# Chain chunks transferred among the last experts, own tokens first in the first normalization, and the shifts of the own scores on GpSimd

## The chip, the cores and the metric

One Trainium2 chip, the same program on 8 of its cores, each with a share of the tokens. The time is that of the device, in microseconds, of the slowest core. Engines are named as in the profile: PE is TensorE, DVE is VectorE, ACT is ScalarE, POOL is GpSimd, SP is SyncE (here it only issues transfers).

## The reference

Four sequences of 256 tokens of width 256, and a context of 64 columns per token, go through four residual stages. Cut to what matters:

```
x = x + L0_xattn(ctx, layernorm(x))   # (1-g)*adj + g*0.5*(A + A^T), A = sigmoid(sim) kept
                                      # where sim >= its row's 76th largest value
x = x + L0_ffn(layernorm(x))          # 16 experts, top 4 of the router, gate*sigmoid(1.702*gate)*(up+1)
x = x + L1_xattn(layernorm(x), ctx)   # 16 heads of 16, causal, keys and values from ctx
x = x + L1_ffn(layernorm(x))          # thought = last token's norm @ agg; four steps of
                                      # thought += gelu(norm(thought) @ d1) @ d2;
                                      # out = norm(x + sigmoid(x @ gate_w) * (thought @ bc_w))
```

## The kernel before

Two cores share a sequence. Each has 128 own tokens and, because the thought starts from it, the sequence's last token as a 129th column. Most tiles are therefore 128 x 129, with the model's width on the partitions. The program is written engine by engine; each engine runs its list in order and waits on semaphores.

**First normalization** (PE L424 to L458, DVE L1097 to L1118, POOL L990 to L998). `adj` is what the first stage adds. PE sums it with the residual into `x1t` (own tokens, a token per partition) in bank 6. DVE takes its statistics (L1099, L1100), POOL the power -1/2 of the variance (`x1_power`, L990), and DVE writes the normalized tokens `xnt` (L1111), which PE turns (L450) for ACT and DVE to copy to `xn`. The last token goes its own way: `last_cen` (L1097), `x1last` (L1104), two sums on PE (L437), three small DVE operations (L1107 to L1109), a second power, and its column of `xn` (L1113). POOL's `res0` (L998) is part of the residual. `keep_warm` (L345) issues matmuls of 128 x 512 whose result nobody reads. The router's logits (L458) and the first expert follow.

**Experts** (PE `gate_up` and `down`, ACT `gates` and `swishes`, DVE `ups`, `scored` and `products`). Iteration `e` runs `gate_up(e)` and `down(e - 3)`. Three experts (1 to 3) are split in two float16 halves; their raw weights are staged in the slots of experts 11 to 13, so SP issues each of these once a third of POOL's work (`w_lo`) is done. The weights of what follows, the chain, come as 13 chunks of 128 x 512 (256 KB) through 4 stage buffers. `chunk(i)` splits one, the high part on ACT (L866), the low part on DVE (L1166), at the iteration that `FIRST_CHUNK` gives. SP issues chunks 0 to 3 early, then all experts, then each further chunk as `chain_lo` says that its buffer is free.

**Attention and thought** (after `x2`, L1201). The table `orders()` gives, for each engine, the order in which it runs the steps of two chains: the own tokens' attention and the last token's chain. `scores` of 8 pairs of heads go to PSUM; `maxima(j)` takes the maxima of a pair on DVE (`mx`, L1329) and scales them into the exponential's bias (`nb`, L1330); `exps(j)` on ACT (L902) follows; `turn(j)` turns the result on PE (L618), and ACT (L911) and DVE (L1334) copy it in two halves; `values(j)` (L631) multiplies with the values. `turn` of a pair reuses the bank of another pair's scores, and so waits for its exponentials. The thought's steps are `last_*`, `aggregate`, `thought`, and four times `first` (PE L729 to L736), `variance`, `activations`, `gelu` (ACT L916) and `second`.

The lines that put a chunk in its iteration, and SP's loop:

```
if FIRST_CHUNK + i * (NE - 1 - FIRST_CHUNK) // NCHUNK == e:    # 5 5 6 7 8 8 9 10 11 11 12 13 14
    chunk(i)
...
for i in range(NSTAGE, NCHUNK):
    sp.wait_ge(chain_lo, i - NSTAGE + 1)
    sp.dma_start(...)
```

## Time and profile before

| | |
|---|---|
| time, median of 3 runs | 124.0 us (123.96 to 124.2) |
| the profiled execution | 124.28 us |
| its span, on the slowest core (core 3) | 122.5 us |
| spans of the eight cores, 0 to 7 | 120.2, 122.1, 120.3, 122.5, 122.2, 122.1, 120.5, 120.8 us |
| their mean granted clock | 0.885, 0.861, 0.846, 0.877, 0.860, 0.860, 0.886, 0.891 |
| busy on core 3: PE, DVE, ACT, POOL | 108.3, 88.1, 63.5, 32.8 us |
| moved by the transfers | 17.69 MB, most of it before 58 us |

### The profile page before, as it was taken

The page shows a single profiled execution, that of the slowest core. Times are in us where ns is not written, and L with a number is a line of the kernel's source. Part 1 is how long each engine was busy: PE and PEld are TensorE (multiplying, and loading weights), DVE is VectorE, ACT ScalarE, POOL GpSimd, SP SyncE. Part 2 cuts the span into 40 slices and gives each one's busy share as a digit, 9 for nine tenths or more (in the row PEclk, how much of TensorE's full clock was granted, in tenths as well). Part 3 has the DMA queues.
Part 4 walks back from the last instruction along what each step waited for, and adds up shares of the span by engine and source line. Part 5 has one row for each costly group of instructions (what it writes and reads, how often), then busy time and mean ns, then how long its engine had stood idle before and what let it go on. Part 6 is the DMA issues. An engine that isn't in the chain of part 4 may idle for free.

```text
span 122.5 us, 3014 instructions; the slowest of 8 cores (120.2 to 122.5 us)
## 1 busy us (share of the span) xinstructions
PE 108.3 (88%) x1146; PEld 87.2 (71%) x1146; DVE 88.1 (72%) x313; ACT 63.5 (52%) x147; POOL 32.8 (27%) x59
## 2 busy tenths in 40 slices
PE   6899999989999998995699999999889999778920
PEld 1367834869989998994699999764266999655600
DVE  0159999877576459963999774677999989777461
ACT  4106882949976787405866567202879842111200
POOL 4012799750732269700000000020001101105310
PEclk9999999999999999999999999999995555555555
DMA  2699999999999999981644000000000000000001
GB/s 63 104 215 296 324 311 315 358 309 365 321 313 336 310 337 337 338 276 41 171 105 157 3 0 0 0 5 0 0 5 0 0 8 0 5 0 5 0 0 43
DMA packets 5216, 17.69 MB, mean 144 GB/s; under 512 B 721, under 2 KB 1169, under 8 KB 5202
## 3 DMA queue, kind: packets, MB, share of 16 engines
q1 hardware_dynamic: 5202, 17.50, 46.4%
q8 instruction: 9, 0.15, 0.4%
q14 instruction: 5, 0.04, 0.1%
HBM read 17.37 MB, written 0.13 MB: 143 GB/s over the span
## 4 chain that ended last, share of the span: by engine, by line
PE 59%; DVE 16%; DMA 9%; issue 8%; POOL 3%; ACT 2%; POOLq 1%; DVEq 0%
PE bank L481 11%; DMA stage<-in_chain 9%; PE bank L345 8%; PE bank L499 8%; DVE mx L1329 4%; PE bank L478 4%; PE bank L618 3%; PE bank L729 2%; PE bank L736 2%; PE bank L376 2%; PE bank L389 2%; PE bank L631 2%; PE bank L392 1%; PE bank L677 1%; DVE chain L1166 1%
## 5 line engine op out<-in xcount | busy, mean ns | idle before, releaser
L481 PE MATMUL bank<-xn,slots 128*128 128x129 f32 x208 | 25.6, 276 | 0.0
L481 PEld LDWEIGHTS bank<-xn,slots 128*128 128x128 f32 x208 | 24.2, 191 | 0.0
L499 PE MATMUL bank<-h,slots 128*128 128x129 f32 x104 | 13.7, 279 | 3.1 <-DVE h L1161 3.1
L829 ACT ACTIVATE g<-bank,gb 128x129 f32<-128x129 f32 x32 | 10.0, 363 | 10.3 <-PE bank L481 9.6
L499 PEld LDWEIGHTS bank<-h,slots 128*128 128x128 f32 x104 | 12.4, 191 | 3.8 <-DVE h L1161 3.8
L1166 DVE SCALAR_TENSOR_TENSOR chain<-stage,chain 128x512 f16<-128x512 f32 x13 | 9.8, 764 | 6.4 <-ACT chain L866 6.3
L345 PE MATMUL bank<-ones 128*128 128x512 f16 x32 | 11.8, 512 | 1.2 <-POOL mhalf L940 1.2
L1145 DVE TENSOR_SCALAR u<-bank,ub 128x129 f32<-128x129 f32 x32 | 9.6, 344 | 2.6 <-PE bank L481 2.5
L958 POOL TENSOR_TENSOR slots<-slots 128x512 f16<-128x512 f32 x9 | 10.2, 1163 | 3.8 <-DVE sc L1135 3.8
L866 ACT ACTIVATE chain<-stage 128x512 f16<-128x512 f32 x13 | 7.8, 616 | 4.2 <-DMA stage<-in_chain 4.2
L1027 POOL TENSOR_TENSOR crstd<-cvar,mhalf 128x1 f32<-128x1 f32 x5 | 2.7, 547 | 25.7 <-DVE cvar L1266 25.7
L1153 DVE SCALAR_TENSOR_TENSOR u<-u,scB 128x258 f32<-128x258 f32 x16 | 8.0, 507 | 0.9 <-ACT scB L859 0.8
L838 ACT ACTIVATE t<-g,limit 128x258 f32<-128x258 f32 x16 | 8.2, 512 | 0.4
L1006 POOL TENSOR_TENSOR rstd<-vare,mhalf 128x2 f32<-128x2 f32 x1 | 0.7, 715 | 28.5 <-DVE vare L1080 28.5
L345 PEld LDWEIGHTS bank<-ones 128*128 128x128 f16 x32 | 3.9, 129 | 5.4 <-issue 3.3
L902 ACT ACTIVATE slots<-bank,nb 128x256 f32<-128x256 f32 x16 | 6.6, 471 | 1.7 <-DVE nb L1330 1.7
L618 PE MATMUL bank<-pack,slots 128*128 128x128 f32 x32 | 7.5, 396 | 0.0
L1161 DVE TENSOR_TENSOR h<-t,u 128x258 f32<-128x258 f32 x16 | 7.4, 465 | 0.0
L1058 DVE MAX8 top<-scB 128x8 f32<-128x256 f32 x18 | 6.8, 422 | 0.0
L1062 DVE MATCH_REPLACE8 scB<-top,scB 128x256 f32<-128x256 f32 x16 | 6.5, 418 | 0.0
L911 ACT ACTIVATE slots<-bank 128x512 f16<-128x512 f32 x8 | 4.6, 592 | 3.1 <-PE bank L618 3.1
L1329 DVE TENSOR_REDUCE mx<-bank 128x2 f32<-128x512 f32 x8 | 5.5, 682 | 0.3 <-PE bank L602 0.3
(287 smaller groups left out, 216.5 us busy)
## 6 DMA issues: line engine op xcount, KB each, us to landing
slots<-in_experts SPq DMA_DIRECT2D x16, 768.0 KB, 18.6
stage<-in_chain SPq DMA_DIRECT2D x13, 256.0 KB, 8.3
pack<-in_pack SPq DMA_DIRECT2D x1, 604.0 KB, 9.0
late<-in_late SPq DMA_DIRECT2D x1, 256.0 KB
xT<-in_xT SPq DMA_DIRECT2D x1, 129.0 KB, 2.3
wkv<-in_wkv SPq DMA_DIRECT2D x1, 128.0 KB, 3.5
xtok<-in_xtok SPq DMA_DIRECT2D x1, 128.0 KB, 8.9
out_x<-slots SPq DMA_DIRECT2D x1, 128.0 KB, 1.7
```

The costliest lines, as they stand in the source:

```text
L345: pe.matmul(b[:, :], ones16[:, :], ones16[:, :].unsqueeze(1).broadcast_to([P, 4, P]), start=True, stop=True)
L481: mm = pe.matmul(o, w32(e, which, kt, m), xn[:, kt, :], start=(kt == 0), stop=(kt == KT - 1))
L499: mm = pe.matmul(o, w32(e, 2, kt, m), h[:, e % RING, kt, :], start=False, stop=(last and m == kt == KT - 1))
L618: mm = pe.transpose(turn_bank(j)[:, c:c + P], pr[:, hd, kt * P:(kt + 1) * P], ident)
L829: act.activation(g[:, e % RING, m, :], bank[e % 2][:, m * TC:(m + 1) * TC], ACT.Relu, scale=-1 / WS if split(e) else -1.0, bias=gb[:, e, m ...
L838: act.activation(t[:, e % RING], g[:, e % RING], ACT.Gelu_apprx_sigmoid, scale=-1.0, bias=limit[:, :]).then_inc(swish_done, 1)
L866: act.activation(chain16[:, 0, c], stage_chunks[:, i % NSTAGE, :], ACT.Copy, scale=WS).then_inc(chain_hi, 1)
L958: ins = pool.tensor_tensor(w[:, WE + at:WE + at + third], split_stage(i)[:, at:at + third], w[:, at:at + third], ALU.subtract)
L1145: dve.tensor_scalar(u[:, e % RING, m, :], bank[2 + e % 2][:, m * TC:(m + 1) * TC], ub1[:, e, m:m + 1], scale * (1 + GLIM), ALU.add, ALU.mi ...
L1153: dve.scalar_tensor_tensor(u[:, e % RING], u[:, e % RING], scale * (1 - GLIM), over(scB[:, e, :]), ALU.max, ALU.mult).then_inc(u_scored, 1)
L1166: dve.scalar_tensor_tensor(chain16[:, 1, c], stage_chunks[:, i % NSTAGE, :], WS, chain16[:, 0, c], ALU.mult, ALU.subtract).then_inc(chain_ ...
L1329: link("dve", dve, dve.tensor_reduce(mx[:, two], pairs(scores_bank(j)[:, :], 2), AXX, ALU.max))
```

## The change

It has three parts.

**Chunks.** SP issues chunks 4 and 5 ahead of expert 14 and chunk 6 ahead of expert 15 (`CHUNKS_BEFORE`), each with its wait on `chain_lo`. `CHUNK_AT` writes the iterations out: chunk 6 moves from expert 9 to 10, chunk 9 from 11 to 12, chunk 10 stays at 12, and the others stay where they were.

**First normalization.** `warm_rounds(9, 10, 2)` goes. DVE makes `xnt` ahead of the last token's three operations, and the last token's column of `xn` behind the copy of the own tokens; that column gets a semaphore of its own (`xlast_ready`). PE multiplies the own tokens' logits first. POOL makes `res0` ahead of the two powers.

**Attention.** The scale and shift that make `nb` leave DVE for POOL (`shift`, eight times, semaphore `s_shift`), and the maximum no longer waits for its own step. The orders of all engines change: on PE `turn.0` comes ahead of `last_column`, `values.0` and `values.1` come earlier, `turn.7` later by one `values`; on ACT `turn.0` comes ahead of `exps.3`, and `turn.2` ahead of `exps.7`; on DVE `norm_constants` comes first, `turn.0` ahead of `last_x3`, and `maxima.4` and `maxima.7` change places with their neighbours.

```diff
@@ -46,7 +46,8 @@
 GROUPS = [range(0, FIRST_SPLIT)] + [range(i, min(NE, i + GROUP)) for i in range(FIRST_SPLIT, NE, GROUP)]
 VW = HD + 1
 PS = 1024.0
-FIRST_CHUNK = 5
+CHUNK_AT = (5, 5, 6, 7, 8, 8, 10, 10, 11, 12, 12, 13, 14)
+CHUNKS_BEFORE = {14: (4, 5), 15: (6,)}
 KEYS_AT = FIRST_SPLIT + NSPLIT + 1
 LAG = 3
 NSTAGE = 4
@@ -74,21 +75,22 @@
 
     text = {
         "pe": (
-            "own_spread masks.0 last_query own_q last_scores scores.0 masks.1 last_turn scores.1 last_values masks.2 last_column "
-            "turn.0 last_project scores.2 aggregate turn.1 turn.2 turn.3 first.0 values.0 turn.4 turn.5 second.0 turn.6 values.1 "
-            "first.1 values.2 turn.7 values.3 values.4 values.5 second.1 values.6 values.7 first.2 own_turn own_x3 second.2 first.3 "
+            "own_spread masks.0 last_query own_q last_scores scores.0 masks.1 last_turn scores.1 last_values turn.0 last_column "
+            "masks.2 last_project scores.2 aggregate turn.1 values.0 turn.2 turn.3 first.0 turn.4 values.1 turn.5 second.0 turn.6 "
+            "values.2 first.1 values.3 values.4 turn.7 values.5 second.1 values.6 values.7 first.2 own_turn own_x3 second.2 first.3 "
             "own_norm_turn gates second.3 broadcast "),
         "act": (
-            "own_q last_exps exps.0 exps.1 exps.2 exps.3 exps.4 exps.5 turn.0 exps.6 turn.1 exps.7 turn.2 gelu_table turn.3 gelu.0 "
+            "own_q last_exps exps.0 exps.1 exps.2 turn.0 exps.3 exps.4 exps.5 exps.6 turn.1 turn.2 exps.7 gelu_table turn.3 gelu.0 "
             "turn.4 turn.5 turn.6 turn.7 gelu.1 own_turn gelu.2 own_norm_turn gelu.3 gates "),
         "dve": (
-            "last_norm own_norm norm_constants last_query own_q last_max maxima.0 maxima.1 last_turn maxima.2 maxima.3 last_values "
-            "maxima.4 last_column maxima.5 last_x3 maxima.6 x3_variance maxima.7 aggregate thought turn.0 variance.0 turn.1 first.0 "
-            "activations.0 turn.2 gelu_low.0 turn.3 second.0 turn.4 variance.1 first.1 turn.5 activations.1 turn.6 gelu_low.1 "
-            "turn.7 second.1 attended variance.2 first.2 own_turn activations.2 gelu_low.2 own_x3 second.2 own_norm_out variance.3 "
-            "first.3 own_norm_turn activations.3 gelu_low.3 second.3 "),
+            "norm_constants last_norm own_norm last_query own_q last_max maxima.0 maxima.1 last_turn maxima.2 maxima.3 maxima.4 "
+            "last_values maxima.5 last_column turn.0 last_x3 maxima.6 x3_variance aggregate maxima.7 thought turn.1 variance.0 "
+            "first.0 activations.0 turn.2 gelu_low.0 turn.3 second.0 turn.4 variance.1 first.1 turn.5 activations.1 turn.6 "
+            "gelu_low.1 turn.7 second.1 attended variance.2 first.2 own_turn activations.2 gelu_low.2 own_x3 second.2 own_norm_out "
+            "variance.3 first.3 own_norm_turn activations.3 gelu_low.3 second.3 "),
         "pool": (
-            "power.1 power.2 power.3 power.4 own_power.0 power.5 x3_beta "),
+            "shift.0 shift.1 shift.2 shift.3 shift.4 shift.5 shift.6 power.1 shift.7 power.2 power.3 power.4 own_power.0 power.5 "
+            "x3_beta "),
     }
     return {engine: [(x.split(".")[0], [int(n) for n in x.split(".")[1:]]) for x in line.split()] for engine, line in text.items()}
 
@@ -235,9 +237,10 @@
...
+        s_shift = sem("s_shift")
@@ -324,15 +327,20 @@
             for i in range(NSTAGE):
                 sp.dma_start(stage_chunks[:, i, :], a["chain"][:, i * CHUNK:(i + 1) * CHUNK]).then_inc(in_chain[i], 16)
             expert(RAW_AT - 1)
+            def next_chunk(i):
+
+                sp.wait_ge(chain_lo, i - NSTAGE + 1)
+                sp.dma_start(stage_chunks[:, i % NSTAGE, :], a["chain"][:, i * CHUNK:(i + 1) * CHUNK]).then_inc(in_chain[i % NSTAGE], 16)
+
             for e in range(RAW_AT, NE):
                 if e < RAW_AT + NSPLIT:
 
                     sp.wait_ge(w_lo, e - RAW_AT + 1)
+                for i in CHUNKS_BEFORE.get(e, ()):
+                    next_chunk(i)
                 expert(e)
-            for i in range(NSTAGE, NCHUNK):
-
-                sp.wait_ge(chain_lo, i - NSTAGE + 1)
-                sp.dma_start(stage_chunks[:, i % NSTAGE, :], a["chain"][:, i * CHUNK:(i + 1) * CHUNK]).then_inc(in_chain[i % NSTAGE], 16)
+            for i in range(CHUNKS_BEFORE[NE - 1][-1] + 1, NCHUNK):
+                next_chunk(i)
             sp.wait_ge(fin_ready, 1)
             sp.dma_start(a["out"], out[:, :]).then_inc(out_done, 16)
             sp.wait_ge(out_done, 16)
@@ -417,9 +425,6 @@
             pe.wait_ge(res0t_ready, 1)
             x1t = bank[6][:, 0:D]
             pe.matmul(x1t, ident, res0t[:, :], start=True, stop=False)
-            warm_rounds(9, 10, 2)
-
-
             pe.wait_ge(adj_ready, 1)
             pe.matmul(x1t, ident, adj[:, 0, 1:1 + D], start=False, stop=False)
             pe.matmul(bank[6][:, 0:P], adj[:, 0, 1:1 + P], ident, start=False, stop=False)
@@ -452,8 +457,11 @@
             adjusted(1).then_inc(x1_mm, 1)
 
 
-            pe.wait_ge(ln_out, 3)
-            for i in range(2):
+            for i in (1, 0):
+                if i == 1:
+                    pe.wait_ge(ln_out, 2)
+                else:
+                    pe.wait_ge(xlast_ready, 1)
                 for kt in range(KT):
                     mm = pe.matmul(bank[6][:, i * NE:(i + 1) * NE], xn[:, kt, i:i + P], rw[:, kt, :], start=(kt == 0), stop=(kt == KT - 1))
             mm.then_inc(logit_mm, 1)
@@ -813,7 +821,8 @@
 
             act.wait_ge(xnt_mm, 1)
             act.activation(xn[:, 1, 1:TC], bank[3][:, 0:P], ACT.Copy).then_inc(ln_out, 1)
-            act.wait_ge(ln_out, 3)
+            act.wait_ge(ln_out, 2)
+            act.wait_ge(xlast_ready, 1)
             act.activation(xh[:, 0], xn[:, :, :], ACT.Copy).then_inc(xhi_ready, 1)
             act.wait_ge(kv_mm, 2)
             act.activation(val[:, :, 0:D], pairs(bank[1][:, :]), ACT.Copy).then_inc(kv_ready, 1)
@@ -879,7 +888,7 @@
                 if split(e - 2):
                     highs(e - 2)
                 for i in range(NCHUNK):
-                    if FIRST_CHUNK + i * (NE - 1 - FIRST_CHUNK) // NCHUNK == e:
+                    if CHUNK_AT[i] == e:
                         chunk(i)
 
 
@@ -897,7 +906,7 @@
                 act.activation(pl[:, :], bank[6][0:NH, 0:SEQ], ACT.Exp, scale=HD ** -0.5 / WS, bias=mxl[:, 1:2]).then_inc(last_exp, 1)
 
             def exps(j):
-                act.wait_ge(s_max, j + 1)
+                act.wait_ge(s_shift, j + 1)
                 for hd in (2 * j, 2 * j + 1):
                     act.activation(pr[:, hd, :], scores_bank(j)[:, hd % 2 * SEQ:(hd % 2 + 1) * SEQ], ACT.Exp, scale=HD ** -0.5 / WS,
                                    bias=nb[:, hd:hd + 1]).then_inc(p_exp, 1)
@@ -991,11 +1000,11 @@
 
             for n in range(3):
                 low_third(1, n)
-            x1_power(0)
-            x1_power(1)
             pool.wait_ge(cen0_ready, 1)
             pool.wait_ge(rs0_ready, 1)
             pool.tensor_tensor(res0[:, :, :], cen0[:, :, :], over(mean0[:, :]), ALU.mult).then_inc(res0_ready, 1)
+            x1_power(0)
+            x1_power(1)
 
             pool.wait_ge(sc_ready, 1)
             for n in range(3):
@@ -1037,7 +1046,13 @@
                 link("pool", pool, pool.tensor_scalar(x3b[:, :], x3[:, :], xmean[:, :], None, ALU.add))
                 pool.tensor_tensor(x3b[:, :], x3b[:, :], late[:, 1, :], ALU.add).then_inc(x3b_ready, 1)
 
-            run = {"power": chain_power, "own_power": own_power, "x3_beta": x3_beta}
+            def shift(j):
+
+                two = slice(2 * j, 2 * j + 2)
+                pool.wait_ge(s_max, j + 1)
+                pool.tensor_scalar(nb[:, two], mx[:, two], -HD ** -0.5 / WS, math.log(PS), ALU.mult, ALU.add).then_inc(s_shift, 1)
+
+            run = {"power": chain_power, "own_power": own_power, "shift": shift, "x3_beta": x3_beta}
             for name, args in run_order["pool"]:
                 run[name](*args)
             own_power(1)
@@ -1102,17 +1117,17 @@
             dve.wait_ge(x1last_mm, 1)
             dve.wait_ge(last_part, 1)
             dve.tensor_tensor(x1last[:, :, 0], last_cen[:, :], bank[5][:, 300:300 + KT], ALU.add).then_inc(x1last_ready, 1)
+            dve.wait_ge(x1rstd_ready, 1)
+            dve.tensor_scalar(xnt[:, :], bank[6][:, 0:D], x1mean[:, 0:1], x1rstd[:, 0:1], ALU.subtract, ALU.mult).then_inc(xnt_ready, 1)
             dve.wait_ge(x1stat_mm, 1)
             last_sum, last_square = bank[5][:, 305:306], bank[5][:, 304:305]
             link("dve", dve, dve.tensor_scalar(last_var[:, :], last_sum, last_sum, last_square, ALU.mult, ALU.subtract))
             dve.tensor_scalar(x1var[:, 1:2], last_var[:, :], -1.0 / D, EPS, ALU.mult, ALU.add).then_inc(x1var_ready, 1)
             link("dve", dve, dve.scalar_tensor_tensor(last_cen[:, :], last_sum.broadcast_to([P, KT]), -D ** -0.5, x1last[:, :, 0], ALU.mult, ALU.add))
-            dve.wait_ge(x1rstd_ready, 1)
-            dve.tensor_scalar(xnt[:, :], bank[6][:, 0:D], x1mean[:, 0:1], x1rstd[:, 0:1], ALU.subtract, ALU.mult).then_inc(xnt_ready, 1)
-            dve.wait_ge(x1rstd_ready, 2)
-            dve.tensor_scalar(xn[:, :, 0], last_cen[:, :], x1rstd[:, 1:2], None, ALU.mult).then_inc(ln_out, 1)
             dve.wait_ge(xnt_mm, 1)
             dve.tensor_copy(xn[:, 0, 1:TC], bank[7][:, 0:P]).then_inc(ln_out, 1)
+            dve.wait_ge(x1rstd_ready, 2)
+            dve.tensor_scalar(xn[:, :, 0], last_cen[:, :], x1rstd[:, 1:2], None, ALU.mult).then_inc(xlast_ready, 1)
             dve.wait_ge(x1_mm, 1)
             dve.wait_ge(res0_ready, 1)
             dve.tensor_tensor(x1[:, :, :], pairs(bank[4][:, 0:KT * TC]), res0[:, :, :], ALU.add).then_inc(x1_ready, 1)
@@ -1195,7 +1210,7 @@
                     for par in range(2):
                         keys_of((e - KEYS_AT - 2) // 2, par)
                 for i in range(NCHUNK):
-                    if FIRST_CHUNK + i * (NE - 1 - FIRST_CHUNK) // NCHUNK == e:
+                    if CHUNK_AT[i] == e:
                         chunk(i)
             dve.wait_ge(acc_mm, NE)
             dve.scalar_tensor_tensor(x2[:, :, :], pairs(bank[4][:, 0:KT * TC]), 1 / WS, x1[:, :, :], ALU.mult, ALU.add).then_inc(ln_x, 1)
@@ -1326,8 +1341,7 @@
 
                 two = slice(2 * j, 2 * j + 2)
                 dve.wait_ge(s_mm, j + 1)
-                link("dve", dve, dve.tensor_reduce(mx[:, two], pairs(scores_bank(j)[:, :], 2), AXX, ALU.max))
-                dve.tensor_scalar(nb[:, two], mx[:, two], -HD ** -0.5 / WS, math.log(PS), ALU.mult, ALU.add).then_inc(s_max, 1)
+                dve.tensor_reduce(mx[:, two], pairs(scores_bank(j)[:, :], 2), AXX, ALU.max).then_inc(s_max, 1)
 
             def lows_turned(j):
                 dve.wait_ge(phi_ready, j + 1)
```

On SP's queue, from the late constants to the output, `slots<-in_experts` is one expert (768 KB) and `stage<-in_chain` one chunk (256 KB). Before:

```order
L322 DMA late<-in_late 128x512
L323 DMA rows<-in_rows 1x512
L325 DMA stage<-in_chain 128x512 x4
L311 DMA slots<-in_experts 128x1536 x6
L335 DMA stage<-in_chain 128x512 x9
L337 DMA out_x<-slots 128x256
```

and now:

```order
L328 DMA stage<-in_chain 128x512 x4
L314 DMA slots<-in_experts 128x1536 x4
L333 DMA stage<-in_chain 128x512 x2
L314 DMA slots<-in_experts 128x1536
L333 DMA stage<-in_chain 128x512
L314 DMA slots<-in_experts 128x1536
L333 DMA stage<-in_chain 128x512 x6
L345 DMA out_x<-slots 128x256
```

Three of the nine late chunks moved in between the last three experts.

On DVE, in the first normalization, `xnt` and `xn` are the own tokens' and the last token's results. Before:

```order
L1104 TENSOR_TENSOR x1last<-last_cen,bank 128x2
L1107 TENSOR_SCALAR last_var<-bank 128x1
L1108 TENSOR_SCALAR x1var<-last_var 128x1
L1109 SCALAR_TENSOR_TENSOR last_cen<-bank,x1last 128x2
L1111 TENSOR_SCALAR xnt<-bank,x1mean,x1rstd 128x256
L1113 TENSOR_SCALAR xn<-last_cen,x1rstd 128x2
L1115 COPY xn<-bank 128x128
```

and now:

```order
L1119 TENSOR_TENSOR x1last<-last_cen,bank 128x2
L1121 TENSOR_SCALAR xnt<-bank,x1mean,x1rstd 128x256
L1124 TENSOR_SCALAR last_var<-bank 128x1
L1125 TENSOR_SCALAR x1var<-last_var 128x1
L1126 SCALAR_TENSOR_TENSOR last_cen<-bank,x1last 128x2
L1128 COPY xn<-bank 128x128
L1130 TENSOR_SCALAR xn<-last_cen,x1rstd 128x2
```

The wide `xnt` moved ahead of three narrow operations, and the last token's result behind the copy.

On ACT, from the own query to the second gelu's operand, `slots<-bank,nb` are exponentials (two for a pair of heads), `slots<-bank 128x512` are turned pairs and `ACT_TABLE_LOAD` brings the gelu's table. Before:

```order
L893 ACTIVATE q<-bank 128x256
L897 ACTIVATE pl<-bank,mxl 16x256
L902 ACTIVATE slots<-bank,nb 128x256 x12
L911 ACTIVATE slots<-bank 128x512
L902 ACTIVATE slots<-bank,nb 128x256 x2
L911 ACTIVATE slots<-bank 128x512
L902 ACTIVATE slots<-bank,nb 128x256 x2
L911 ACTIVATE slots<-bank 128x512
L907 ACT_TABLE_LOAD
```

and now:

```order
L902 ACTIVATE q<-bank 128x256
L906 ACTIVATE pl<-bank,mxl 16x256
L911 ACTIVATE slots<-bank,nb 128x256 x6
L920 ACTIVATE slots<-bank 128x512
L911 ACTIVATE slots<-bank,nb 128x256 x8
L920 ACTIVATE slots<-bank 128x512 x2
L911 ACTIVATE slots<-bank,nb 128x256 x2
L916 ACT_TABLE_LOAD
```

The first turned pair moved ahead of six exponentials, the third ahead of two.

## Rows read from the trace of the kernel before

**Rows 1.** The page: its first line, the clock in 40 slices, the experts' transfers.

```profile
span 122.5 us, 3014 instructions; the slowest of 8 cores (120.2 to 122.5 us)
...
PEclk9999999999999999999999999999995555555555
...
slots<-in_experts SPq DMA_DIRECT2D x16, 768.0 KB, 18.6
```

**Rows 2.** Timeline of core 3, first normalization: start us, busy us, engine, line, operation.

```profile
20.20 3.39 POOL L958 TENSOR_TENSOR slots<-slots 128x512 f16<-128x512 f32 x3
...
22.37 1.24 DVE L1097 SCALAR_TENSOR_TENSOR last_cen<-cen,mean,scB 128x2 f32<-128x2 f32 x1
...
24.01 0.43 DVE L1099 BATCH_NORM_STATS2 x1stat<-bank 128x6 f32<-128x256 f32 x1 [0.39 <-PE bank L427]
...
24.92 0.57 POOL L990 TENSOR_TENSOR x1rstd<-x1var,mhalf 128x1 f32<-128x1 f32 x1 [1.33 <-DVE x1var L1101]
...
26.23 0.54 DVE L1111 TENSOR_SCALAR xnt<-bank,x1mean,x1rstd 128x256 f32<-128x256 f32 x1
26.72 0.73 POOL L998 TENSOR_TENSOR res<-cen,mean 128x258 f32<-128x258 f32 x1
26.79 0.69 DVE L1113 TENSOR_SCALAR xn<-last_cen,x1rstd 128x2 f32<-128x2 f32 x1
...
26.83 0.44 PE L450 MATMUL bank<-pack,xnt 128*128 128x128 f32 x2 [0.44 <-DVE xnt L1111]
```

**Rows 3.** Timeline of core 3, experts 8 to 10 and the end of the experts.

```profile
56.45 1.31 ACT L866 ACTIVATE chain<-stage 128x512 f16<-128x512 f32 x2 [4.17 <-DMA stage<-in_chain]
...
59.39 1.16 PE L499 MATMUL bank<-h,slots 128*128 128x129 f32 x8 [2.71 <-DVE h L1161]
...
76.73 0.43 DVE L1201 SCALAR_TENSOR_TENSOR x<-bank,x 128x258 f32<-128x258 f32 x1 [1.94 <-PE bank L499]
```

**Rows 4.** Chain of work that ended last, core 3: start us, us, what.

```profile
22.66 0.43 PE bank L345 x2
...
45.27 11.16 DMA stage<-in_chain
...
65.91 1.78 PE bank L481 x16
...
68.59 1.79 PE bank L481 x16
```

**Rows 5.** Timeline of core 6, the same places as rows 3.

```profile
57.57 1.16 PE L499 MATMUL bank<-h,slots 128*128 128x129 f32 x8 [0.55 <-DVE h L1161]
...
74.90 0.43 DVE L1201 SCALAR_TENSOR_TENSOR x<-bank,x 128x258 f32<-128x258 f32 x1 [1.94 <-PE bank L499]
```

**Rows 6.** Busy time and instructions of core 4 by stretch, then clock, DMA share, GB/s.

```profile
24.00:29.00 5.00, 4.55 (x28) 4.05 (x28) 2.87 (x11) 3.05 (x8) 1.82 (x3) 0.76 0.99 350
29.00:45.00 16.00, 15.99 (x168) 15.33 (x168) 8.80 (x36) 10.43 (x30) 4.52 (x5) 0.86 1.01 329
```

**Rows 7.** Timeline of core 4, end of the experts.

```profile
76.45 0.43 DVE L1201 SCALAR_TENSOR_TENSOR x<-bank,x 128x258 f32<-128x258 f32 x1 [1.95 <-PE bank L499]
```

**Rows 8.** Timeline of core 3, ACT, DVE and PE from the first maximum to `second.0`.

```profile
85.84 0.17 DVE L1330 TENSOR_SCALAR nb<-mx 128x2 f32<-128x2 f32 x1
...
86.05 3.33 ACT L902 ACTIVATE slots<-bank,nb 128x256 f32<-128x256 f32 x8 [0.70 <-DVE nb L1330]
...
91.94 2.63 PE L618 MATMUL bank<-pack,slots 128*128 128x128 f32 x12
...
97.91 0.61 PE L729 MATMUL bank<-apart,chain 128*128 128x1 f16 x16
```

**Rows 9.** Core 3 while chunk 4 is in flight, columns as in rows 6.

```profile
45.27:56.45 11.18, 10.82 (x100) 10.45 (x97) 8.75 (x17) 4.46 (x12) 5.99 (x5) 1.00 0.86 291
```

**Rows 10.** Timeline of core 3, one small operation of POOL.

```profile
18.59 0.23 POOL L980 TENSOR_SCALAR x0s<-rstd 128x1 f32<-128x1 f32 x1
```

**Rows 11.** Timeline of core 3, SP's queue, the last six experts.

```profile
22.79 13.64 SPq L311 DMA_DIRECT2D slots<-in_experts  x6
```

4 lines of the change are left out of this document (2 added, 2 removed).

## The prediction

> **What bounds the kernel now.** I read the page first, for the span, TensorE's (PE's) clock row and the transfers [rows 1]. Shares of busy time mix unlike stages, so I cut the span at three places and asked each what ends last there: the first normalization (to about 28.6 us), the sixteen experts (to 76.7 us), and attention with the thought chain (to the end).
>
> In the first normalization [rows 2] the reader is to see one chain across three engines. PE stops for 0.44 us before it turns the normalized own tokens at 26.83 us, because VectorE (DVE) makes `xnt` only at 26.23 us. The reciprocal root that `xnt` needs was there at 24.92 + 0.57 = 25.49 us. `xnt` is late because three small operations for the last token stand ahead of it, the first of which waits for PE.
>
> In the experts on core 3 [rows 3] ScalarE (ACT) stands for 4.17 us, from 52.28 to 56.45 us, before it splits chunk 4 of the chain's weights, which had been in flight since 45.27 us [rows 4]. ACT then comes late to the gates of expert 9, DVE to the products of expert 7, and PE waits 2.71 us for these at 59.39 us. The same stop for chunk 4 is worth 0.55 us on core 6 [rows 5]; on cores 0, 2 and 7, whose rows repeat the pattern, it lies between 0.45 and 1.75 us.
>
> Cores 1, 4 and 5 show no such stop, as they reach chunk 4 late. On core 4 the granted clock is 0.76 of full in 24 to 29 us and 0.86 in 29 to 45 us [rows 6]. With two levels only (1.2 and 2.4 GHz) these means are 2 x 0.24 x 5 + 2 x 0.14 x 16 = 6.9 us at the lower, which costs PE up to half, 3.4 us. Core 3 has full clock there [rows 1].
>
> So two kinds of core end together: core 3 makes `x2` at 76.73 us, core 4 at 76.45 us; core 6 does at 74.90 us [rows 3, 5, 7]. What comes after `x2` on core 3 takes 122.5 - 77.16 = 45.3 us [rows 1, 3]. A gain counts only as far as every core has it.
>
> **The change, part by part.**
>
> *First normalization.* Two 128x512 warm matmuls go, 0.43 us of PE [rows 4] in a run of work that PE does back to back. DVE's statistics of the own tokens, which follow PE, would start at 23.58 instead of 24.01 us, were it not for `last_cen`: two columns wide, it takes 1.24 us and ends at 23.61 us, as the third that GpSimd (POOL) subtracts ends (20.20 + 3.39 = 23.59 us) [rows 2]. I take 23.62 us. POOL's power stands 0.91 us behind their start (24.92 - 24.01), so at 24.53 us; it takes 0.57 us; and `xnt`, now ahead of the last token's operations, starts at about 25.15 us. PE turns it 0.60 us behind its start, as before, at 25.75 us: 1.08 us earlier.
>
> POOL's `res0` (0.73 us) moves ahead of the powers, to 23.6 to 24.35 us, before the power is due: nothing waits. In its old place it costs something. The last token's `xn`, two columns, takes 0.69 us and ends just as `res0` does (27.48 and 27.45 us), and DVE's copy stands behind it [rows 2]; the like operation `nb` takes 0.17 us with POOL idle [rows 8]. I count it within the 1.0 us below. The Trainium skill (SBUF — State Buffer, on the shared port pair) states that VectorE and GpSimd lock one pair of ports for a whole instruction; the trace agrees in those two rows, and the rule speaks against the third edit, which gives GpSimd eight operations beside VectorE's: by it each might be held until a DVE operation ends.
>
> The last token's column comes at about 26.9 us now, and PE takes the own tokens' logits first, so it need not wait. Logits and `gate_up(0)` come 1.0 us earlier by this. The ends are 0.4 us (the warm matmuls alone) and 1.3 us.
>
> *Chunks.* SyncE (SP) puts chunks 4 and 5 ahead of expert 14, and chunk 6 ahead of expert 15. Chunk 4 waited behind both, 2 x 0.79 MB; at 291 GB/s [rows 9] that is 5.4 us. It lands at about 51.1 us on core 3 instead of 56.45, and ACT, 1.0 us earlier than before, asks for it at 51.3 us. Its wait goes, and PE's 2.71 us. What is late next is chunk 7: it stands behind expert 15 as before, with three chunks ahead of it, at 56.45 + 3 x 0.26 MB / 291 GB/s = 59.1 us. ACT asks for it with expert 10, at about 57.1 us, and stands 2.0 us. DVE then has chunk 7 and the products of expert 9 by 61.4 us, PE asks for them at 60.9 us. I charge core 3 with 0.5 us (ends: 0, and 2.0 us if nothing absorbs it). On core 6 the old stop was small because its data came earlier; it pays nothing. Experts 8, 10 and 12 have two chunks now and expert 9 none: 2 x 0.68 us of DVE beside some 1.3 us for an expert is still within the 2.68 us that PE takes for one (65.91 to 68.59 us) [rows 4]. No term.
>
> `x2` is then complete on core 3 at 77.16 - 1.0 - 2.7 + 0.5 = 74.0 us, on core 6 at 75.33 - 1.0 - 0.55 = 73.8 us, and on core 4 at 76.88 - 1.0 = 75.9 us if its clock falls again, 72.5 us if it doesn't.
>
> *Tail.* Eight DVE operations, `nb`, go to POOL: 0.17 us each [rows 8] and 0.02 us of hop behind the maximum, 1.5 us in all, the most that this can give. I don't take it, for DVE then waits. POOL takes 0.23 us for a small scale and shift [rows 10], and another hop, so the exponentials start 0.15 us later. Eight of them run 3.33 us [rows 8], 0.83 us for each pair, so ACT becomes the bound of this stretch; and the new order holds it: `turn.0` needs the sixth exponential, at 88.7 us, and ACT stands while PE turns, 0.5 us at full clock. Walking the queues with these durations, the last token's column comes 0.1 us later than now (PE has `turn.0` ahead of it), `thought` 0.3 us earlier, and ACT is at the first gelu 0 to 0.4 us earlier. PE's twelve transposes take 2.63 us, most of it at half clock, and `values.0` and `values.1` now both stand ahead of `second.0`, which comes at 98.0 to 98.5 us instead of 97.91 [rows 8]. One `values` less then stands ahead of `second.1`, 0.3 us. For the tail I take -0.3 us, nearest to the row of the exponentials, which ACT must still run one after the other; the ends are -1.5 us (all of DVE's saving) and +1.0 us (ACT's stop, doubled at half clock, and never made up). `gsum` and `bsum` move from ahead of the last token's query to ahead of its norm; DVE waits for POOL's power in the new place, and in the old one PE's own queries hide them: nothing.
>
> **Sum.** The latest core has `x2` at 74.0 us, so the span is 74.0 + 45.3 - 0.3 = 119.0 us. The profiled execution took 124.28 us for a span of 122.5 us, so 1.8 us lie outside: **120.8 us**. That is 3.5 us below its own time and 3.2 us below the median of 124.0 us, as the profiled execution ran 0.3 us above the median.
>
> **Rivals.**
> 1. *The clock falls at the first normalization.* For it: three of eight cores show it, and the change takes two warm matmuls out just ahead of where it falls. Against it: the stretch of small matmuls gets a microsecond shorter and loses its stop of 0.44 us, and core 3, with the same work, keeps full clock [rows 1, 2, 6]. If it falls on core 4 again, the time is 75.9 + 45.3 - 0.3 + 1.8 = 122.7 us; on a core as late as core 6 `x2` comes at 73.8 + 3.4 us, and the time is 124.0 us. The Trainium skill (TensorE: Matmul & The Clock Gate, What's actually happening) calls the throttled state the default, released by activity, so by it the missing warm matmuls count against the change.
> 2. *Expert 14 comes late.* SP issued the last six experts from 22.79 to 36.43 us, held only by POOL's thirds [rows 11]. Now expert 14 waits for chunks 0 and 1 to be split; the first such issue was at 45.27 us [rows 4], so it goes at about 46 us, 10 us later. PE wants it at 68.59 - 3.7 = 64.9 us. From 18.6 us after its issue, which is the median landing of all experts [rows 1], it costs something; if it took 24 us it would cost 5.1 us, and the time would be 125.8 us, slower than before. Against it: those 18.6 us are mostly queueing, and the queue would then hold little more than one expert.
> 3. *The chunk still comes late*, so that the change does not do what it says: if one DMA engine lags behind the others and its part of chunk 4 lands no sooner, only the other terms stay, 124.28 - 1.0 - 0.3 = 123.0 us.
> 4. *The tail gives back*: ACT, waiting for PE's turn and POOL's shifts, loses 1.0 us where I have a gain of 0.3 us: 122.0 us.
>
> **How the numbers follow.** Forecast 0.60 (its own range 119.7 to 121.8 us, from the ends of its terms), the clock 0.25, expert 14 late 0.03, the chunk late 0.04, the tail 0.08. The range of 119.7 to 122.9 us takes in the forecast's own, the tail, and the clock where it falls now; it leaves out the clock on the latest core, the late chunk and the late expert, and what lies below. Only expert 14, or two rivals at once, end at 124 us or above. About 0.2% (0.25 us) is what a measurement of this kernel can tell from no change: faster 0.92, same 0.04, slower 0.04.
>
> **What would show it.** PE's turn of `xnt` at about 25.7 us, with no stop or a small one; the last token's `xn` at 0.15 us; no wait of ACT for chunk 4 beyond 1 us, and one of 0 to 2 us for chunk 7 on the slowest core; PE's stops for products under 0.6 us everywhere; a clock of 1.00 from 24 to 45 us on all cores; `x2` at 73 to 74 us on the latest; maxima 0.6 us apart, and yet 45 us from `x2` to the end. A clock below 0.9 in 24 to 29 us on any core, or a stop of PE for expert 14, would make the forecast wrong.

## The result, and the profile after

The changed kernel took 120.71 us (median of 4 runs on one chip, 120.24 to 127.64) against 124.01 us for the kernel before beside it: a ratio of 0.9716, 95% interval 0.9677 to 0.9755. The forecast was 120.8 us. The profiled execution took 120.79 us, for a span of 119.0 us on core 3. One of the four runs, 127.64 us, was disturbed on one die; ratios, and the times given for a kernel, leave such runs out from here on.

That the total comes within 0.1 us of the forecast is luck. It hides two misses of about a microsecond each that cancel: the experts gave more than forecast, and the attention took something instead of giving. The parts follow in the order of the program.

The page of after, for the lines of [rows 1]:

```profile
span 119.0 us, 3010 instructions; the slowest of 8 cores (115.8 to 119.0 us)
...
PEclk9999596899999999999999999999955555555555
...
GB/s 56 124 221 305 327 310 341 337 326 342 369 310 346 344 320 270 208 265 341 147 196 66 0 0 0 6 0 0 0 6 0 0 6 3 6 0 6 0 0 44
...
L507 PE MATMUL bank<-h,slots 128*128 128x129 f32 x104 | 13.6, 278 | 0.4 <-DVE h L1176 0.4
```

The same row of the page of before:

```profile
L499 PE MATMUL bank<-h,slots 128*128 128x129 f32 x104 | 13.7, 279 | 3.1 <-DVE h L1161 3.1
```

TensorE's (PE's) idle time ahead of the experts' products fell from 3.1 us to 0.4 us. The clock's lower half now begins at 87 us. The row of the transfers dips to 208 GB/s at about 48 us: SyncE (SP) held experts 14 and 15 back for the chunks and the queue ran short, but PE waited for neither expert.

Timeline of core 3 after, the first normalization (start us, busy us), for [rows 2]:

```profile
21.21 0.79 DVE L1112 SCALAR_TENSOR_TENSOR last_cen<-cen,mean,scB 128x2 f32<-128x2 f32 x1
...
23.05 0.73 POOL L1005 TENSOR_TENSOR res<-cen,mean 128x258 f32<-128x258 f32 x1
...
24.15 0.57 POOL L999 TENSOR_TENSOR x1rstd<-x1var,mhalf 128x1 f32<-128x1 f32 x1 [0.37 <-DVE x1var L1116]
...
24.76 0.54 DVE L1121 TENSOR_SCALAR xnt<-bank,x1mean,x1rstd 128x256 f32<-128x256 f32 x1 [0.58 <-POOL x1rstd L999]
...
25.45 0.38 PE L455 MATMUL bank<-pack,xnt 128*128 128x128 f32 x2
...
26.35 0.23 DVE L1130 TENSOR_SCALAR xn<-last_cen,x1rstd 128x2 f32<-128x2 f32 x1
```

`xnt` now waits for the root that it needs and for nothing else; PE turns it at 25.45 us (26.83 before) without a stop. `res0` is over before the power is due, and the last token's `xn`, a two-column operation of VectorE (DVE), takes 0.23 us with no operation of GpSimd (POOL) beside it, instead of the 0.69 us that it took beside `res0`. `last_cen` is no such case: POOL's thirds still run beside it, and it ends as one of them does, at 22.00 us, as it did before (23.61 us, a third ending at 23.59 us); it is shorter because it started nearer to that end.

Busy time of cores 3 and 6 after by stretch (busy us and instructions of PE, PEld, DVE, ACT, POOL, then clock, DMA share, GB/s), for [rows 6]:

```profile
core 3: us, PE busy (x) PEld busy (x) DVE busy (x) ACT busy (x) POOL busy (x), PEclk, DMA share, GB/s
24.00:29.00 5.00, 4.99 (x43) 4.77 (x42) 3.51 (x20) 2.59 (x7) 1.12 (x2) 1.00 1.02 345
29.00:45.00 16.00, 15.64 (x194) 14.73 (x193) 10.42 (x29) 12.68 (x37) 6.75 (x7) 1.00 0.99 338
85.00:95.00 10.00, 10.00 (x151) 8.43 (x149) 8.05 (x36) 8.69 (x20) 1.71 (x5) 0.59 0.01 2
...
core 6: us, PE busy (x) PEld busy (x) DVE busy (x) ACT busy (x) POOL busy (x), PEclk, DMA share, GB/s
...
85.00:95.00 10.00, 9.01 (x172) 7.15 (x170) 8.70 (x44) 8.85 (x21) 1.71 (x5) 1.00 0.01 3
```

The granted clock is 1.00 in the stretches of 24 to 29 us and 29 to 45 us; it is on the other seven cores too. In 85 to 95 us it is not: 0.59 on core 3 and 1.00 on core 6.

Timeline of core 3 after, experts, for [rows 3]:

```profile
51.08 1.13 ACT L875 ACTIVATE chain<-stage 128x512 f16<-128x512 f32 x2
51.75 9.32 SPq L333 DMA_DIRECT2D stage<-in_chain  x6
52.63 1.16 PE L507 MATMUL bank<-h,slots 128*128 128x129 f32 x8
...
56.69 1.13 ACT L875 ACTIVATE chain<-stage 128x512 f16<-128x512 f32 x2
```

ScalarE (ACT) finds chunk 4 landed at 51.08 us, without a wait, and chunk 7, the first of the six issued from 51.75 us on, landed when it asks at some 57 us. `x2` is complete at 73.08 us on core 3 and at 71.80 to 73.51 us on all (74.9 to 77.2 before). From there to the end of the span core 3 takes 119.0 - 73.08 = 45.9 us, where it took 45.3 us. For the comparisons below each core's tail is measured from the end of that operation to the end of DVE's last one: before, 43.0 to 43.2 us on every core; after, 43.2 to 43.8 us on the five cores whose clock falls at 87 us and 41.8 to 42.3 us on the three where it falls at 95 us or later. Against the end of `x2` the first five fall at 13.7 to 14.3 us, hardly sooner than the cores of before did (14.2 to 15.3 us, one at 19.0); before, the tail didn't depend on it.

### The profile page after: what moved, and what is told of

Read it like the earlier page. It is cut to its first block, busy times and chain, and to the rows that moved or that the text cites. A ratio compares the mean times of both kernels' runs of the same rounds, so it can differ in the third digit from the quotient of the medians.

```text
span 119.0 us, 3010 instructions; the slowest of 8 cores (115.8 to 119.0 us)
## 1 busy us (share of the span) xinstructions
PE 104.1 (87%) x1144; PEld 84.8 (71%) x1144; DVE 86.8 (73%) x305; ACT 62.9 (53%) x147; POOL 34.3 (29%) x67
## 4 chain that ended last, share of the span: by engine, by line
PE 51%; issue 10%; DVE 9%; ACT 9%; POOL 8%; DMA 7%; SPq 2%; POOLq 1%; DVEq 0%; ACTq 0%
PE bank L489 14%; PE bank L507 10%; DMA pack<-in_pack 7%; PE bank L626 6%; POOL slots L967 3%; PE bank L353 3%; PE bank L737 2%; ACT slots L911 2%; PE bank L744 2%; PE bank L610 2%; PE bank L639 1%; PE bank L568 1%; PE bank L685 1%; ACT g L838 1%; PE bank L486 1%
## 5 line engine op out<-in xcount | busy, mean ns | idle before, releaser
L626 PE MATMUL bank<-pack,slots 128*128 128x128 f32 x32 | 8.0, 409 | 0.9 <-ACT slots L911 0.9
L626 PEld LDWEIGHTS bank<-pack,slots 128*128 128x128 f32 x32 | 5.6, 209 | 1.3 <-ACT slots L911 1.3
```

Source lines behind the costliest of these rows:

```text
L626: mm = pe.transpose(turn_bank(j)[:, c:c + P], pr[:, hd, kt * P:(kt + 1) * P], ident)
```

## The experiments

All times are of eight cores, each kernel beside the kernel before on the same chip.

### One part of the change at a time

`e1_chunks_only` is before with `CHUNKS_BEFORE`, `next_chunk` and `CHUNK_AT`; `e2_norm_only` has the first normalization alone; `e3_attention_only` the shifts and orders alone; `e4_no_attention` is after without these.

```diff
e1:
-FIRST_CHUNK = 5
+CHUNK_AT = (5, 5, 6, 7, 8, 8, 10, 10, 11, 12, 12, 13, 14)
+CHUNKS_BEFORE = {14: (4, 5), 15: (6,)}
...
e2:
-            warm_rounds(9, 10, 2)
-            pe.wait_ge(ln_out, 3)
-            for i in range(2):
+            for i in (1, 0):
...
e3:
-                dve.tensor_scalar(nb[:, two], mx[:, two], ...).then_inc(s_max, 1)
+                pool.tensor_scalar(nb[:, two], mx[:, two], ...).then_inc(s_shift, 1)
...
```

> Only the chunks' part of the change. My theory: the parts don't add. PE's stops for chunk 4 go on cores 0, 2, 3, 6 and 7 (2.7 us on the worst), but the cores whose clock falls at the first normalization never had that stop and keep their fall, so x2 on the latest core goes from 77.1 to some 76.7 us: 123.6 us, 0.3 to 0.4 us faster than before. Rival, local gains add: the 2.7 us of core 3 show, 121.3 us.

> Only the first normalization's part. My theory: no core's clock falls in 24 to 45 us, gate_up(0) comes 1.1 us earlier, but chunk 4 lands when it did (its transfer is bound by the bytes ahead of it), so ACT's wait for it grows from 4.2 to some 5.3 us on the worst core and x2 there stays at 77 us: 123.8 to 124.0 us. Rival, local gains add: the latest core gains 1.1 us, 122.9 us.

> Only the attention's part (shifts on GpSimd, new orders). My theory: from x2 to the end a core takes 45.9 us if its clock falls for good some 14 us behind x2, 45.3 us if it comes back once, 44.4 us if it falls later, against 45.3 us before whatever the clock; with eight cores the slowest decides, so 124.0 to 124.6 us, no gain. Rival: the moved shifts save DVE 1.5 us that show at least in part, 123.2 us.

> Chunks and first normalization together, attention as before. My theory: x2 is at 73.1 to 73.5 us as with the whole change, and the old tail of 45.3 us follows whatever the clock: 120.3 to 120.6 us, no slower than the whole change (120.7). Rival, the attention's part is a gain of 0.3 us or more: 121.0 us or above. If the parts added, e1, e2 and this would give the same gain twice over: 124.0 - (124.0 - e1) - (124.0 - e2).

| kernel | us | ratio, interval | `x2` complete, cores | tail, us |
|---|---|---|---|---|
| e1 chunks | 124.0 (median) | 0.998 (0.994 to 1.003) | 72.6 to 77.1 | 42.9 to 43.1 |
| e2 normalization | 122.0 (median) | 0.984 (0.981 to 0.987) | 73.2 to 75.5 | 43.0 to 43.2 |
| e3 attention | 123.9 (median; 122.9 to 124.2) | none given | 74.1 to 77.2 | 41.8 to 43.2 |
| e4 all but attention | 120.5, 120.65 | 0.973 (0.970 to 0.976) | 72.8 to 73.4 | 42.8 to 43.1 |

The parts don't add: alone, the chunks gave nothing, and with the normalization they gave another 1.4 us. The attention's part gave nothing on either side (e3 beside before; e4 beside the changed kernel), as expected. The reason for the chunks stands in the rows of two cores of e1:

```profile
core 3: us, PE busy (x) PEld busy (x) DVE busy (x) ACT busy (x) POOL busy (x), PEclk, DMA share, GB/s
24.00:29.00 5.00, 4.55 (x28) 4.06 (x27) 2.86 (x10) 2.99 (x8) 1.82 (x3) 0.74 0.99 351
29.00:45.00 16.00, 15.99 (x168) 15.25 (x168) 8.87 (x36) 10.43 (x30) 4.59 (x5) 0.87 0.99 337
...
core 1: us, PE busy (x) PEld busy (x) DVE busy (x) ACT busy (x) POOL busy (x), PEclk, DMA share, GB/s
24.00:29.00 5.00, 4.55 (x37) 4.17 (x37) 3.38 (x18) 3.11 (x8) 1.82 (x3) 1.00 0.98 343
```

Core 1 keeps its clock and has `x2` at 73.35 us; core 3 loses it at 26 us and has `x2` at 76.80 us, with no stop for a chunk on either. Some core of the eight loses it, and the latest core is the time. With the chunks gone from the path, the clock alone sets 124.0 us.

How often the clock decides can be read from the kernel before, which ran 47 times beside the experiments. In its profiled execution the three cores that lose the clock [rows 6] end at 122.1 to 122.2 us with a mean granted clock of 0.86, and no other core has both. In 45 of the 47 executions some core took 121.5 us or more at that mean clock; the other two took 121.83 and 122.33 us. So the fall alone is worth about 2 us of the total, and the chunk comes second: the stop of 2.7 us on core 3 matched the clock's cost in the execution that the forecast was read from.

My expectation for e2 fell. I had the wait for chunk 4 growing by all that the start was earlier; the chunk itself came earlier (taken by ACT at 51.9 to 54.0 us, not 56.45), ACT waited 0.41 to 2.89 us on seven cores, PE stopped on five cores for 0.5 to 1.4 us, and only one of the eight cores lost its clock at 25 us. What stands of it is that the earlier start bought nothing by itself: e2 is no faster than the two executions of before without the fall. Its gain is the clock.

### Which edit keeps the clock

`e7_warm_back` is after with the two warm matmuls, `e11_only_warm_out` before without them and else unchanged.

```diff
e7:
             pe.matmul(x1t, ident, res0t[:, :], start=True, stop=False)
+            warm_rounds(9, 10, 2)
e11:
-            warm_rounds(9, 10, 2)
```

> The changed kernel with the two matmuls that held the clock up (the round at 22.7 us) put back. Theory (they cost nothing and hold nothing, the clock's fall at 26 us goes because the second token's work stands first and no narrow matmuls follow one another there for long): xn's turn at 25.4 to 25.6 us on a core without an earlier low stretch, no new fall at 24 to 28 us, x2 complete at 72.9 to 73.6 us, time 120.4 to 120.9 us. Rival (they were on the path, and taking them out was a part of the gain): x2 0.2 to 0.4 us later on all cores, 120.8 to 121.2 us.

> The kernel before with those two matmuls taken out and nothing else. Theory: nothing moves; some core still falls to half clock at 26 to 27 us in each execution and ends the kernel, xn's turn stays 1 us later than in the changed kernel, 123.8 to 124.2 us. Rival (it is their absence, not the new order of the normalization, that keeps the clock from falling at 26 us): no core falls there, x2 complete at 73 to 75 us and 122.0 to 122.9 us.

e7: 120.62, 121.05 and 121.79 us; ratio 0.975 (0.968 to 0.983); `x2` at 72.95 to 73.84 us; no core loses the clock at the first normalization. e11: 123.61 us, 0.996 (0.992 to 0.999). Of its eight cores, 2 and 6 lose the clock. The first of these:

```profile
core 2: us, PE busy (x) PEld busy (x) DVE busy (x) ACT busy (x) POOL busy (x), PEclk, DMA share, GB/s
24.00:29.00 5.00, 4.49 (x27) 4.21 (x26) 2.49 (x9) 3.09 (x7) 1.83 (x3) 0.72 1.01 345
```

So the two warm matmuls are worth at most the half microsecond that e11 shows and hold nothing; the new order of the normalization is what makes the fall rare. Over all profiled executions: with the old order 3, 4, 1 and 2 of eight cores (before, e1, e3, e11) fell to half clock between 25 and 34 us, with the new order 3 of 80 cores (ten executions), two of them behind an earlier low stretch of 7 us that began at 11.5 us, the third for 3.5 us instead of 7. What in the order does it (the stop of 0.44 us that is gone, or the narrow operations) was not separated.

Rare is not gone. The changed kernel was run again as r1 (further down), and in three of its six executions, 122.86 to 122.97 us and not in the table there, one core ended at 121.0 to 121.2 us with a mean granted clock of 0.83 while the others ended by 119.1 us. The profiled one is of these: core 6 is at half clock from 11.5 to 18.5 us and again from 25.25 to 32 us, and has `x2` at 75.82 us. So the 120.7 us of the changed kernel is its time where no core falls there.

### Chunks among the experts, or only converted later

`e8_sp_old_at_new` is after with SP's queue of before.

```diff
-CHUNKS_BEFORE = {14: (4, 5), 15: (6,)}
...
-                for i in CHUNKS_BEFORE.get(e, ()):
-                    next_chunk(i)
                 expert(e)
...
+            for i in range(NSTAGE, NCHUNK):
...
```

> The changed kernel with SyncE's order of before: all chain chunks behind expert 15's weights, ScalarE's and VectorE's conversions where the change put them. Theory (the transfers among the experts are what ends the wait for chunk 4; moving the conversions one expert on hides only part of it): ScalarE waits 0.5 to 3 us for chunk 4 on most cores, TensorE stops 0.3 to 1.5 us for it on some, x2 complete at 73.5 to 74.8 us, time 121.0 to 122.0 us. Rival (the later conversions alone are enough): no stop of TensorE for the chunk, x2 at 73.0 to 73.6, 120.3 to 120.8 us.

It took 121.99 and 123.08 us, 0.986 (0.978 to 0.993). In the profiled execution, a longer one of 126.05 us, ACT waits for chunk 4 on all eight cores, 2.96 to 4.66 us. Core 0, one of the least:

```profile
54.28 1.28 ACT L869 ACTIVATE chain<-stage 128x512 f16<-128x512 f32 x2 [3.06 <-DMA stage<-in_chain]
...
57.20 1.16 PE L501 MATMUL bank<-h,slots 128*128 128x129 f32 x8 [1.57 <-DVE h L1170]
```

The new place of the transfers is what took the stop away, as forecast. I had priced the stop's return at 0.3 to 1.5 us, and it was 1.5 to 3.2 us: the moved conversions are those of chunks 6 and 9, and chunk 4's stays in expert 8, so they hide nothing of its wait. In that execution four cores fell to half clock at 58 us, right behind the stop: a stop of PE of that length costs itself and may cost the clock too, though core 3 of before stopped 2.71 us and kept it. As this execution took 3 to 4 us more than the two above, the highest of these waits may be too high; no shorter one was profiled.

### The attention, taken apart

`r1_after` is the changed kernel again. `e5_shift_old_orders` keeps the shifts on POOL and takes all four orders of before; `e6_orders_nb_dve` keeps the new orders and gives the shifts back to DVE. `e12_filler` fills PE's idle time ahead of `turn.0`; `e13_column_first` swaps two neighbours.

```diff
e5, the four lists of before, with:
+            "shift.0 shift.1 shift.2 shift.3 shift.4 shift.5 shift.6 power.1 shift.7 power.2 ...
e12, PE: "... last_values filler turn.0 last_column "
+                for _ in range(5):
+                    pe.matmul(bank[6][:, 308:396], onesD[:, :], onesD[:, 0:88], start=True, stop=True)
e13, PE:
-            "... scores.1 last_values turn.0 last_column "
+            "... scores.1 last_values last_column turn.0 "
```

> The changed kernel itself once more, beside the three variants of its attention that follow, so that all four are read against the same runs of the kernel before. Both theories expect 120.3 to 120.9 us and a ratio of 0.970 to 0.974. In its profile the second halves of x2 are complete at 72.9 to 73.6 us on every core and the stretch from there to the last operation of VectorE takes 41.8 us on cores whose PE clock stays at 1.00 beyond 94 us, 43.2 to 43.8 us on cores where it falls before 88 us.

> The shifts stay on GpSimd, the four orders of the attention go back to those of before. Theory (the new orders, not the place of the shifts, move the clock's fall in the attention to 87 us, because the first chain's turn stands there before its exponentials are done; and they also bring the shorter 41.8 us at full clock): the clock falls at 87.5 to 94 us as in the kernels with the old attention, the stretch from x2 to the last operation is 42.9 to 43.2 us on all cores, no core shows under 42.5, and the time is 120.3 to 120.7 us. Rival (freeing VectorE of the eight shifts is what makes the tail shorter, the orders only follow it): the stretch is 42.0 to 42.5 us and the time 119.8 to 120.2 us.

> The new orders stay, the shifts go back to VectorE. Theory: 42.2 to 42.6 us from x2 to the last operation at full clock and 43.6 to 44.0 where the clock falls at 87 us, since VectorE has 8 x 0.17 us of shifts more between its maxima; time 120.6 to 121.2 us. Rival (the place of the shifts is worth nothing, VectorE waits for TensorE between the maxima anyway): the same as the changed kernel, 120.3 to 120.8 us, 41.8 to 43.8 us.

> The changed kernel with five more matmuls (128x88, fp32, into columns that nothing reads) between the last token's values and the first chain's turn, where TensorE stood idle 0.88 us at 83.7 to 84.5 us. Theory (that idle time ahead of narrow matmuls is what the clock's fall at 87 us follows, and the fall costs 1.2 to 2.0 us of the tail): no core falls before 90 us, the stretch from x2 to the end is 41.8 to 42.5 us on all cores, time 119.2 to 119.8 us. Rival (the fall comes whatever fills 0.9 us, and the fillers delay the turn where they overrun): falls at 87 us on three to five cores as before, time 120.5 to 121.3 us.

> The changed kernel with two neighbours of TensorE's new order swapped: the last token's column (L717) ahead of the first chain's turn (L626), all else as changed. Theory (what the new orders cost is this: the column stood behind a turn that waited 0.88 us for the sixth exponential and took 0.63 us, so the last token's chain, which ends the kernel, ran 0.7 us late, on every core, and up to 1.5 us more where the clock then fell): the column starts 11.2 to 11.4 us after x2 is complete instead of 12.0, the stretch from x2 to the last operation of VectorE is 41.3 to 41.9 us on all cores, time 119.1 to 119.7 us. Rival (the whole set of new orders is what costs, VectorE's and ScalarE's too): the stretch is 41.8 to 43.5 us and the time 120.2 to 120.8 us, as changed.

"Column" is the start of `last_column` on PE behind the end of `x2`, alike within 0.02 us on all cores of a kernel. The tails are those of the profiled executions.

| kernel | shifts | orders | column, us | tail, us | us | ratio, interval |
|---|---|---|---|---|---|---|
| e4 | DVE | old | 11.95 | 42.8 to 43.1 | 120.5, 120.65 | 0.973 (0.970 to 0.976) |
| e5 | POOL | old | 11.29 | 41.4 to 41.9 | 119.06 to 119.96 | 0.965 (0.958 to 0.972) |
| e6 | DVE | new | 12.80 | 43.0 to 44.8 | 121.82 to 122.06 | 0.986 (0.980 to 0.991) |
| after, r1 | POOL | new | 12.02 | 41.8 to 43.8 | 120.24 to 120.92 | 0.972; 0.976 (0.968 to 0.984) |
| e12 | POOL | new + filler | 12.22 | 42.0 to 42.9 | 120.11 to 120.74 | 0.972 (0.966 to 0.978) |
| e13 | POOL | PE's swap undone | 11.81 | 43.7 to 44.7 | 121.6 to 122.49 | 0.981 (0.976 to 0.986) |

The first four rows are a complete cross, and in it my theory fell and the rival stood, with more gain than it had named. On one chip, the shifts' move gave 1.2 us within the new orders (e6 to r1), and the orders of before gave another 1.2 us with the shifts on POOL (r1 to e5). With the old orders the move shortens the tail by 1.4 us (e4 to e5). So the new orders cost what the move gives. For e6 both theories were too low: 120.6 to 121.2 us at most was expected, and it took 121.8 to 122.1. e5 is **faster than the changed kernel**, 119.06 to 119.96 us beside 120.62 to 120.92 us on the same chip.

Why the orders cost is seen on three engines. DVE of e6, core 4:

```profile
81.53 0.69 DVE L1337 TENSOR_REDUCE mx<-bank 128x2 f32<-128x512 f32 x1 [0.41 <-PE bank L609]
82.26 0.17 DVE L1338 TENSOR_SCALAR nb<-mx 128x2 f32<-128x2 f32 x1
82.34 0.68 DVE L1337 TENSOR_REDUCE mx<-bank 128x2 f32<-128x512 f32 x1
...
84.82 0.69 DVE L1337 TENSOR_REDUCE mx<-bank 128x2 f32<-128x512 f32 x1
85.54 0.17 DVE L1338 TENSOR_SCALAR nb<-mx 128x2 f32<-128x2 f32 x1
85.61 0.15 DVE L1246 RECIPROCAL rl<-bank 16x1 f32<-16x1 f32 x1
85.80 0.47 DVE L1247 SCALAR_TENSOR_TENSOR ol<-bank,rl,pack 16x256 f32<-16x256 f32 x1
```

The new order puts `maxima.4` (84.82 us) ahead of `last_values` (85.61 us), and with the shifts on DVE that is 0.80 us on the last token's path: a maximum and its shift come each 0.81 us. With the shifts on POOL the maxima come 0.6 us apart, and `maxima.4` costs that.

PE of after, core 6 (full clock), then of e5, core 4:

```profile
82.69 1.04 PE L710 MATMUL bank<-val,plT 128*16 128x257 f32 x4
84.61 0.63 PE L626 MATMUL bank<-pack,slots 128*128 128x128 f32 x4 [0.87 <-ACT slots L911]
85.16 0.60 PE L717 MATMUL bank<-one,ol 16*128 16x1 f32 x4
```

```profile
84.82 0.60 PE L716 MATMUL bank<-one,ol 16*128 16x1 f32 x4 [0.21 <-DVE ol L1253]
85.35 0.66 PE L625 MATMUL bank<-pack,slots 128*128 128x128 f32 x4
```

In after PE stands 0.87 us for the sixth exponential and turns, and the column follows; in e5 the column needs only `ol`, and the turn fits behind it. Of the 0.73 us between the two, e13 gives back 0.21 by PE's swap alone; the other half microsecond is DVE's `maxima.4`, as `ol` starts 0.52 us later behind `x2` in e13 than in e5.

But e13 was slower, by about a microsecond, where its theory had it 1 us faster and its rival had no change. The orders of two engines are tied. ACT of after, core 3, then of e13, core 5, then of e5, core 4:

```profile
82.09 2.30 ACT L911 ACTIVATE slots<-bank,nb 128x256 f32<-128x256 f32 x6 [0.92 <-POOL nb L1053]
85.20 0.60 ACT L920 ACTIVATE slots<-bank 128x512 f16<-128x512 f32 x1 [0.81 <-PE bank L626]
85.70 2.29 ACT L911 ACTIVATE slots<-bank,nb 128x256 f32<-128x256 f32 x6
```

```profile
86.01 0.60 ACT L920 ACTIVATE slots<-bank 128x512 f16<-128x512 f32 x1 [1.73 <-PE bank L626]
```

```profile
82.50 4.01 ACT L910 ACTIVATE slots<-bank,nb 128x256 f32<-128x256 f32 x10 [0.78 <-POOL nb L1052]
86.72 0.84 ACT L910 ACTIVATE slots<-bank,nb 128x256 f32<-128x256 f32 x2 [0.20 <-POOL nb L1052]
```

ACT of after stops 0.81 us for the turn between exponentials; with the turn behind the column it stops 1.73 us; in the old order it runs ten exponentials without one. That this stop is what costs e13 its microsecond is an argument from these rows; ACT's order was not changed along with PE's to test it.

The clock takes a part too. In its profiled execution e12 kept it on every core until 93 us or later, and its slowest tail is 42.9 us, not 43.8, with the column 0.2 us late by the fillers (1.35 us of PE in 0.87 us of room). Its median is 120.16 us, 0.6 us below r1's, where I expected about 1.1; beside the first measurement of the changed kernel (ratio 0.972 for both) there is no difference, so the gain in time is not shown. In e5 the clock fell at 87 us on three cores (0, 2 and 6), and their tails of 41.6, 41.9 and 41.4 us lie among those of the others: so the fall costs something only where PE is what the tail waits for.

## Why the forecast came out, point by point

1. **First normalization, 1.0 us earlier: right.** PE's turn of `xnt` came 1.38 us earlier on core 3, of which 0.5 us is that execution's earlier start (POOL's thirds at 19.70 instead of 20.20 us): from the thirds' start to the turn it is 6.63 us before [rows 2] and 5.75 us now, 0.9 us less. The last token's `xn` took 0.23 us where I had 0.15. PE has a new stop of 0.27 us at 33.4 us, for DVE's scale, which I did not foresee.
2. **PE's stops for chunk 4 go (2.7 us on core 3): right**, by SP's new order, as e8 shows.
3. **0.5 us for chunk 7: wrong, 0.0 us.** I put it three transfers behind chunk 4's landing at 56.45 us [rows 3]. On no core of after did ACT wait over 0.2 us for it. The page of before could have told me:

```profile
GB/s 63 104 215 296 324 311 315 358 309 365 321 313 336 310 337 337 338 276 41 171 105 157 3 0 0 0 5 0 0 5 0 0 8 0 5 0 5 0 0 43
```

   After 18 slices of 3.06 us, at 55.1 us, what still comes before the output is (41 + 171 + 105 + 157 + 3) x 3.06 = 1.46 MB. Chunks 8 to 12 are 1.31 MB of it, so no more than 0.15 MB of everything up to chunk 7 was missing: chunks 5 to 7 were nearly there when chunk 4 was complete.
4. **`x2` at 74.0 us on the latest core: 0.5 to 0.9 us too late.** It came at 73.51 us on core 5 and 73.08 on core 3, whose span was the longest: 0.5 us by the step above, the rest by the earlier start.
5. **The clock at the first normalization (rival 1, chance 0.25) did not fall** in the three executions that the result rests on. It did in three of r1's six, which took 122.9 us against the rival's 122.7. That it would not fall was in the forecast, but as a saving on cores that were not the slowest. It was more than half of the result: about 2 of the 3.3 us, and without it the whole chunk edit measures nothing (e1).
6. **Tail -0.3 us: wrong in sign, +0.6 us** on the slowest core (rival 4, with a price of +1.0). The last token's column came 0.06 us later than before, as I had it (0.1), and ACT stood 0.81 us for the turn where I had 0.5. My walk of the queues had `second.0` 0.1 to 0.6 us later behind `x2`, and it came 0.26 us later on core 3 (21.0 instead of 20.75 us); the step that failed is the one behind it, where I counted on getting that back and 0.3 us more: from `second.0` to the end core 3 took 22.75 us, and 22.4 us before. Two things I had not seen. DVE's saving brings the column 0.67 us forward (e5), and the new orders spend it. And with them PE at half clock is the bound: `second.0` starts 21.0 us after `x2` on core 3, without a stop of PE, against 19.95 us on core 6 at full clock, where PE waits 0.5 us for ACT; before it was 20.6 to 20.75 us on all. I took the exponentials as the floor of this stretch, and e5, with the same exponentials, is 1.4 us shorter than before: the end of my range, -1.5 us, was the right price of the shifts.
7. **POOL beside DVE.** A shift took 0.19 us on POOL with DVE at work, 0.17 us on DVE, and moving the eight gained. The Trainium skill (SBUF — State Buffer, Who interferes with whom) has the two engines lock one pair of ports for a whole instruction. The trace agrees where POOL's neighbour is wide, in `last_cen` (1.24 us before, 0.79 after, ending with a third in both) and `xn` (0.69 and 0.23), and shows no cost of it among the shifts. The prediction read the rule too widely: the same section of the Trainium skill takes `tensor_reduce` on Trainium2 out of it, and the maxima beside the shifts are such reductions.

The sum: 73.08 + 45.9 + 1.8 = 120.8 us, against 74.0 + 45.0 + 1.8. Steps 3, 4 and 6 missed, by +0.9 us in the attention and -0.9 us ahead of it, and cancelled by luck.
